# Causal attention whose steps run on over the halves of a sequence, with its score mask made by contraction rows and a select; final normalisation in 16 pieces

### Which function is being tuned?

```python
def attention(x, W_kqv, m):                      # x [8, 1024, 256]
    k, q, v = split(x @ W_kqv, 3)                # 16 heads of 16
    score = q @ k.T / sqrt(256) + m[head] * (key - query)
    score = where(key <= query, score, -inf)
    return softmax(score) @ v

x = layernorm(x + linear_attention(x))
x = layernorm(x + spectral_ffn(x))
x = layernorm(x + attention(x, W_kqv, m))
x = layernorm(x + attention_and_moe(x))          # 8 experts, top 2
```

### What does the change do?

The halves are now one row of 384 steps with no drain between them; the row maxima are 19 steps ahead, four in each step; the product with the values comes two steps behind the scores instead of one, and the transposed output three steps behind. The mask of the scores that go to the exponential is no longer a matmul: contraction rows 111 to 126 of the operands hold 16 rows by which all blocks of 8 keys that lie wholly after or before the right place get -1e30 (one is the padding row), the diagonal 128 columns are a matmul of 128 rows, the other columns one of 111 rows, and behind the exponential GpSimd sets what is left above the diagonal to zero with one select of four heads by 128 columns in place. The mask matmul of the row maxima stays. Loads of the residual and stores of the result go by half sequences. The final normalisation works in 16 pieces of 512 rows, four consecutive rows to a partition, with six loads ahead, scaled in place, and with stores on the SyncE queue. The tick semaphores go from all stages. Lines of the reworked bookkeeping (the operand loads of SyncE, the wrappers of the numbering) are left out here.

```diff
...
                 sp.wait_ge(h_done.sem, h_done.at(i, NPAIR - 1))
-                sp.sem_inc(ticks.sem, 1)
                 if more_x:
...
-    MAX_UNITS = [[(hd, t, kc) for hd in range(g * G, g * G + G) for t in range(NT) for kc in range(1 + (t >= 4))]
-                 for g in range(2)]
-    NM = len(MAX_UNITS[0])
-    def ring_uses(more):
-        steps, n = [], 0
-        for k in range(NS + 2):
-            gaps = [[] for _ in range(5)]
-            if more:
-                for gap in range(MAX_COUNTS[k]):
-                    gaps[gap].append(("max", n))
-                    n += 1
-            if k == 1:
-                gaps[0].insert(0, ("guard", 0, 1))
-            if k == 14 and more:
-                gaps[0].insert(0, ("guard", 1, 0))
-            if k >= 2 and STEPS[k - 2][2] == 4 * STEPS[k - 2][1] + 3:
-                gaps[2].insert(0, ("out", STEPS[k - 2][0] * 2 + STEPS[k - 2][1]))
-            steps.append(gaps)
-        return steps
-    MAX_COUNTS = [4] * (NS - 2) + [2] * 4
-    RING_USES = [ring_uses(more) for more in (False, True)]
-    PROLOGUE_ORDER = [("max", n) for n in range(2 * NM)]
-    PROLOGUE_ORDER.insert(NM + 1, ("guard", 1, 0))
-    ORDER = [[use for gaps in steps for gap in gaps for use in gap] for steps in RING_USES]
-    PROLOGUE_USES, USES = len(PROLOGUE_ORDER), len(ORDER[1])
-    assert USES % 3 == 0
+    HALVES = 2 * N
+    K_STEPS = HALVES * NS
+    GROUP_STEPS = NS // 2
+    GROUPS = 2 * HALVES
+    UNITS = [(hd, t, kc) for hd in range(G) for t in range(NT) for kc in range(1 + (t >= 4))]
+    NM = len(UNITS)
+    assert NM == 4 * GROUP_STEPS
+    LEAD = 7
+    LAST = K_STEPS + 10
+    def step_of(k):
+        return STEPS[k % NS]
+    def is_diagonal(k):
+        g, c, j = step_of(k)
+        return j >= 4 * c
+    def output_of(k):
+        if not 0 <= k < K_STEPS:
+            return None
+        g, c, j = step_of(k)
+        return k // NS * 4 + g * 2 + c if j == 4 * c + 3 else None
+    def ring_uses(k):
+        gaps = [[] for _ in range(4)]
+        n = k + LEAD + GROUP_STEPS
+        if n // GROUP_STEPS < GROUPS:
+            for gap in range(4):
+                gaps[gap].append(("max", n // GROUP_STEPS, n % GROUP_STEPS * 4 + gap))
+        if (k + LEAD) % GROUP_STEPS == 0 and 0 < (k + LEAD) // GROUP_STEPS < GROUPS:
+            gaps[1].insert(0, ("guard", (k + LEAD) // GROUP_STEPS))
+        if output_of(k - 3) is not None:
+            gaps[2].insert(0, ("out", output_of(k - 3)))
+        return gaps
+    AHEAD = [use for k in range(-LEAD - GROUP_STEPS, 0) for gap in ring_uses(k) for use in gap]
+    AHEAD.insert(NM + 2, ("guard", 0))
+    RING = {use: at for at, use in enumerate(
+        AHEAD + [use for k in range(LAST) for gap in ring_uses(k) for use in gap])}
+    DIAGONAL = {k: n for n, k in enumerate(k for k in range(K_STEPS) if is_diagonal(k))}
...
-            def scores(i, half, k, head):
-                g, c, j = STEPS[k]
+            def ring_use(use):
+                if use[0] == "max":
+                    row_max(use[1], use[2])
+                elif use[0] == "guard":
+                    turn_guard(use[1])
+                else:
+                    turn_output(use[1])
+            def scores(k, head):
+                g, c, j = step_of(k)
+                h = k // NS
                 lo, n = width(c, j)
                 pair, hh = head // 2, head % 2
                 hd = g * G + head
-                diagonal = j >= 4 * c
-                if k % 12 == 0 and head == 0:
-                    pe.wait_ge(guard_in[g].sem, guard_in[g].at(i, half))
-                bank = s_bank[pair]
-                if hh == 0:
-                    pe.wait_ge(exp_done.sem, exp_done.at(i, (half * NS + k - 1) * 2 + pair))
-                mm = pe.matmul(bank[:, hh, 0:n], aug["k"][half][0:ROWS, hd, j * P:j * P + P],
-                               aug["q"][half][0:ROWS, hd, lo:lo + n], start=True, stop=not diagonal)
-                if diagonal:
-                    mm = pe.matmul(bank[:, hh, 0:P], eye_b[:, :], mask[:, 1, :], start=False, stop=True)
+                if k % GROUP_STEPS == 0 and head == 0:
+                    pe.wait_ge(guard_in[g].sem, guard_in[g].at(h))
+                if hh == 0 and k >= 1:
+                    pe.wait_ge(exp_done.sem, exp_done.at(k - 1, pair))
+                keys, queries = aug["k"][h % 2][:, hd, j * P:j * P + P], aug["q"][h % 2][:, hd, lo:lo + n]
+                past = 0
+                if is_diagonal(k):
+                    past = P
+                    mm = pe.matmul(s_bank[pair][:, hh, 0:P], keys, queries[:, 0:P], start=True, stop=True)
+                if past < n:
+                    mm = pe.matmul(s_bank[pair][:, hh, past:n], keys[0:ROWS], queries[0:ROWS, past:n], start=True,
+                                   stop=True)
                 if hh == 1:
                     mm.then_inc(s_ready.sem, 1)
-            def values(i, half, k):
-                g, c, j = STEPS[k]
+            def values(k):
+                g, c, j = step_of(k)
+                h = k // NS
                 lo, n = width(c, j)
-                if k == 0:
-                    pe.wait_ge(v_in.sem, v_in.at(i, half))
-                pe.wait_ge(exp_done.sem, exp_done.at(i, (half * NS + k) * 2 + 1))
-                if j == 0:
-                    pe.wait_ge(ot_copied.sem, ot_copied.at(i, half * 4 + g * 2 + c - 1))
+                out = h * 4 + g * 2 + c
+                if k % NS == 0:
+                    pe.wait_ge(v_in[h % 2].sem, v_in[h % 2].at(h // 2))
+                if is_diagonal(k):
+                    pe.wait_ge(masked.sem, masked.at(DIAGONAL[k]))
+                else:
+                    pe.wait_ge(exp_done.sem, exp_done.at(k, 1))
+                if j == 0 and out >= 1:
+                    pe.wait_ge(ot_copied.sem, ot_copied.at(out - 1))
                 for hh in range(G):
-                    mm = pe.matmul(av_bank[hh * VW:hh * VW + VW, lo - 512 * c:512], v[half][:, j, g * G + hh, :],
+                    mm = pe.matmul(av_bank[hh * VW:hh * VW + VW, lo - 512 * c:512], v[h % 2][:, j, g * G + hh, :],
                                    pt[:, k % 3, hh, 0:n], start=(j == 0), stop=(j == 4 * c + 3))
                 mm.then_inc(av_done.sem, 1)
...
+            for use in AHEAD:
+                ring_use(use)
+            for k in range(K_STEPS + 3):
+                for gap, uses in enumerate(ring_uses(k)):
+                    if k < K_STEPS:
+                        scores(k, gap)
+                    for use in uses:
+                        ring_use(use)
+                if 2 <= k < K_STEPS + 2:
+                    values(k - 2)
...
+            for k in range(K_STEPS + 2):
+                if k < K_STEPS:
+                    g, c, j = step_of(k)
+                    lo, n = width(c, j)
+                    for pair in range(2):
+                        act.wait_ge(s_ready.sem, s_ready.at(k, pair))
+                        if pair == 0 and k >= 3:
+                            act.wait_ge(av_done.sem, av_done.at(k - 3))
+                        act.activation(pt[:, k % 3, 2 * pair:2 * pair + 2, 0:n], s_bank[pair][:, :, 0:n],
+                                       ACT.Exp).then_inc(exp_done.sem, 1)
+                out = output_of(k - 2)
+                if out is not None:
+                    act.wait_ge(av_done.sem, av_done.at(k - 2))
+                    if out >= 1:
+                        act.wait_ge(att_done.sem, att_done.at(out - 1))
+                    act.activation(ot[:, :], av_bank[:, :], ACT.Copy).then_inc(ot_copied.sem, 1)
...
+            for use in AHEAD:
+                ring_use(use)
+            for k in range(LAST):
+                for uses in ring_uses(k):
+                    for use in uses:
+                        ring_use(use)
+                for c in range(2):
+                    if k >= 44 + 8 * c and (k - 44 - 8 * c) % (2 * NS) == 0:
+                        statistics((k - 44 - 8 * c) // (2 * NS), c)
...
+            def mask_diagonal(k):
+                tile = pt[:, k % 3, :, 0:P]
+                pool.wait_ge(exp_done.sem, exp_done.at(k, 1))
+                pool.affine_select(tile, tile, pattern=[[0, G], [1, P]], base=0, channel_multiplier=-1,
+                                   compare_op=ALU.is_ge, fill=0.0).then_inc(masked.sem, 1)
...
+            split_guard(0)
+            for k in range(LAST):
+                if k < K_STEPS and is_diagonal(k):
+                    mask_diagonal(k)
+                if (k + LEAD) % GROUP_STEPS == 0 and (k + LEAD) // GROUP_STEPS < GROUPS:
+                    split_guard((k + LEAD) // GROUP_STEPS)
+                if output_of(k - 3) is not None:
+                    add_residual(output_of(k - 3))
+                for c in range(2):
+                    if k >= 45 + 8 * c and (k - 45 - 8 * c) % (2 * NS) < 4 and (k - 45 - 8 * c) // (2 * NS) < N:
+                        i, t = (k - 45 - 8 * c) // (2 * NS), (k - 45 - 8 * c) % (2 * NS)
```

(129 more changed lines are left out.)

411 lines of the change are left out of this document (124 added, 287 removed).

### What did one profiled run look like?

How to read it: one execution, slowest core, us unless ns; L and a number is a source line. 1 busy time by engine, 2 the same in 40 slices (tenths; PEclk the granted TensorE clock), 3 DMA queues, 4 the chain that set the end, 5 groups by cost and what they waited for, 6 DMA issues and landing times. The chain is left out here.

```text
span 3540.5 us, 49706 instructions
## 1 busy us (share of the span) xinstructions
PE 2932.8 (83%) x17796; PEld 1914.5 (54%) x17796; DVE 2553.1 (72%) x5175; ACT 1362.5 (38%) x2077; POOL 1295.0 (37%) x1288
## 2 busy tenths in 40 slices
PE   5887878689999999999956777534799999999990
PEld 3454444334444444444423545433699999999980
DVE  4788888498788788788717999958666666666643
ACT  2544444246556556555553444310112211221113
POOL 0233222300220220220226887803455555555532
PEclk8999999869999999999977776655899999999995
DMA  2223223354444444444211221220333343333226
GB/s 81 95 95 107 95 104 116 135 91 68 86 80 79 81 84 80 79 83 83 56 50 35 82 84 61 72 73 21 89 71 58 58 70 70 57 59 69 48 28 193
DMA packets 211086, 276.67 MB, mean 78 GB/s; under 512 B 38873, under 2 KB 170586, under 8 KB 207416
## 3 DMA queue, kind: packets, MB, share of 16 engines
q1 hardware_dynamic: 169624, 214.11, 24.3%
q0 software_dynamic: 32896, 51.01, 8.7%
q10 hardware_dynamic: 8320, 8.39, 0.7%
HBM read 164.04 MB, written 109.40 MB: 77 GB/s over the span
## 5 line engine op out<-in xcount | busy, mean ns | idle before, releaser
L1032 DVE TENSOR_REDUCE b_cmax<-b_ring 128x1 f32<-128x512 f32 (+3 forms) x1536 | 773.1, 552 | 178.6 <-PE b_ring L899 139.0
L1011 ACT ACTIVATE b_pt<-b_s 128x1024 f32<-128x1024 f32 (+3 forms) x768 | 607.6, 811 | 439.4 <-PE b_s L934 333.4
L899 PE MATMUL b_ring<-b_aug_k,b_aug_q 108*128 108x512 bf16 (+3 forms) x1536 | 513.5, 343 | 57.2 <-DVE b_aug_k L1118 25.8
L931 PE MATMUL b_s<-b_aug_q,b_aug_k 111*128 111x512 bf16 (+3 forms) x1536 | 496.0, 332 | 2.7 <-ACT b_pt L1011 2.5
L2254 ACT ACTIVATE e_hid<-e_h 128x512 f32<-128x512 f32 x320 | 192.0, 600 | 754.8 <-PE e_h L2212 719.8
L2171 POOL DMA_INDIRECT d_rows_all<-e_out,e_row x160 | 283.5, 1772 | 264.6 <-DVE e_out L2316 228.0
L2226 PE MATMUL e_o<-e_w_high,e_hid_high 128*128 128x256 f32 x1280 | 362.0, 283 | 0.0
L2226 PE MATMUL e_o<-e_w_low,e_hid_high 128*128 128x256 f32 x1280 | 361.6, 283 | 0.0
L2226 PE MATMUL e_o<-e_w_high,e_hid_low 128*128 128x256 f32 x1280 | 358.9, 280 | 0.0
L949 PE MATMUL b_av<-b_pt,b_v 128*32 128x512 f32 (+3 forms) x3072 | 329.6, 501 | 0.0
L1153 POOL TENSOR_TENSOR b_h<-b_xs,b_att 128x256 f32<-128x256 f32 x64 | 46.7, 729 | 763.3 <-DVEq L1058 710.0
(11 more groups left out here) (239 smaller groups left out, 5715.6 us busy)
## 6 DMA issues: line engine op xcount, KB each, us to landing
d_split<-a_parts SPq DMA_DIRECT2D x64, 384.0 KB, 2.6
b_aug_q<-d_split SPq DMA_DIRECT2D x192, 128.0 KB, 4.7
b_aug_k<-d_split SPq DMA_DIRECT2D x192, 128.0 KB, 7.3
d_v<-a_vs SPq DMA_DIRECT2D x8, 2048.0 KB, 6.4
b_v<-d_v SPq DMA_DIRECT2D x16, 1024.0 KB, 5.0
e_w_full<-in_w SPq DMA_DIRECT2D x16, 1024.0 KB, 5.8
a_xt<-in_xT SPq DMA_DIRECT2D x8, 1024.0 KB, 7.3
a_xs<-in_x SPq DMA_DIRECT2D x8, 1024.0 KB, 5.4
```

The source lines that it names most:

```text
L899: mm = pe.matmul(bank[:, 0:n_keys], q[0:SCORE_ROWS, hd, t * P:t * P + P], k[0:SCORE_ROWS, hd, 512 * kc:512 * kc + n_keys], start=True, sto ...
L931: mm = pe.matmul(bank[:, hh, 0:n], aug["k"][half][0:ROWS, hd, j * P:j * P + P], aug["q"][half][0:ROWS, hd, lo:lo + n], start=True, stop=no ...
L1011: act.activation(pt[:, k % 3, 2 * pair:2 * pair + 2, 0:n], s_bank[pair][:, :, 0:n], ACT.Exp).then_inc(exp_done.sem, 1)
L1032: dve.tensor_reduce(cmax[:, g, hd % G, t, kc:kc + 1], ring_bank[at % 3][:, 0:n_keys], AX.X, ALU.max).then_inc(ring_read.sem, 1)
```

### What were the times without the change?

| | before |
|---|---|
| median of three runs | 3546.99 us |
| the profiled execution | 3542.3 us, span 3540.5 us |
| PE / DVE / ACT / POOL busy | 83% / 72% / 38% / 37% |
| causal attention, first row maximum to last store | about 722 to 1832 us |
| ... of it 1200 to 1400 us: PE, DVE, ACT, POOL busy | 195.8, 160.0, 120.1, 30.3 us, granted clock 0.99 |
| final normalisation, first load to the end | 3458 to 3540.5 us |

### What was predicted before the run?

In causal attention TensorE was taken to run nearly without a gap, VectorE next. The sum was 3547 - 66 (attention) + 5 (select) - 22 (final normalisation) = 3464 us, placed at 3462, range 3420 to 3505.

### Faster or slower?

The edit saved 3.0% of the run time.

The changed kernel takes 3441.76 us in the median (3440.28 to 3443.56, four runs) against 3548.26 us before (3542.47 to 3550.38, four runs here): 0.9703 of it, interval 0.9686 to 0.9719. That is 106 us less where 85 were forecast. The profiled execution has a span of 3441.6 us against 3540.5, so the two traces show 99 of them.

The account below looks back on a forecast made before the run.

Parts of the forecast that it names:

- The forecast of attention: Causal attention: masks, drain between halves and stage's ends out, -66 us; selects in, +5 us.
- The masks: Causal attention: 1024 mask matmuls of 128 columns go, 56 us in all, counted as 2 us a half, 32 us.
- The drain between halves: Causal attention: removing the drain saves 33.4 - 31.8 = 1.6 us at each of 15 borders, 24 us.
- The second step of distance: Causal attention: values two steps behind, about 5 us, hide most of the select's wait; no gain of its own counted.
- The select: Causal attention: 256 selects come on GpSimd, estimated 1.5 to 2.4 us each, mostly hidden; 5 us allowed.
- The rival of a slower kernel: Causal attention: select takes 4 us, GpSimd sets the pace at about 73 us a half, about 3650 us; chance of slower 0.05.
- The ends of the stage: Causal attention: fewer maxima ahead of the first scores and a result stored in two parts give some 10 us.
- The final normalisation: Last stage, 82 us from first load: 52 us of DMA at full share, some 8 to fill, about 60 us, -22 us.
- The tick semaphores: All stages: removing the ticks is worth nothing that the prediction can see.

### Why the prediction held, and which of its terms were off

**The cause of the result.** The kernel went from 3548.26 to 3441.76 us, 0.9703 of it. Two stages made it: causal attention lost 63 us (1102.6 to 1039.6 in the traces), the final normalisation 34 (82.2 to 48.4). In attention a row maximum takes 0.55 us before and after; what went is work of TensorE, waits, and falls of TensorE's clock. With one thing undone at a time in the changed kernel, attention grew by 27.8 us (the mask of the scores as a matmul again, without the select), by 19.3 us (each of the halves drained in full before the next one's first scores) and by 10.5 us (the values one step behind the scores). Each of these is shown by its run. Together they are 57.6 us, by the half 1.95 + 1.31 + 0.63 = 3.89 us against the 66.81 - 62.95 = 3.86 us between the two kernels. That this fits so well is in part luck, for the three don't add up where the time was lost.

**What no run undid: the start of a sequence.** Measured between the first exponentials of groups of 12 steps, a quiet group of the kernel before, one with neither a drain nor statistics in it, takes 31.81 us and one of the changed kernel 30.94. But each of the seven groups that open a new sequence took 35.3 to 36.7 us before, 4.0 more than a quiet one in the mean, and takes 32.38 now, 1.4 more: some 18 of the 63 us. The first step of such a group takes 5.4 to 6.0 us before and 2.18 us after, and 1.9 to 2.4 us in each of the three kernels with one thing undone, so none of them brings this part back. One such start in the kernel before (start us, length us), and windows with PE, PEld, DVE, ACT and POOL busy, clock, DMA share, GB/s:

```profile
1035.48 1.40 DVE L1065 BATCH_NORM_STATS2 b_st<-b_h 128x6 f32<-128x256 f32 x4 [0.99 <-POOL b_h L1153]
1037.57 0.56 PE L899 MATMUL b_ring<-b_aug_k,b_aug_q 108*128 108x512 bf16 x1 [2.35 <-DVE b_cmax L1032]
1039.76 0.81 ACT L1011 ACTIVATE b_pt<-b_s 128x768 f32<-128x768 f32 x1 [3.48 <-PE b_s L934]
...
1037.70:1041.10 3.40, 3.40 (x16) 1.90 (x15) 2.69 (x7) 0.81 (x1) 3.10 (x4) 0.50 0.87 278
```

Right behind the drain VectorE waits 0.99 us for GpSimd's last residual sum of the old sequence, takes the statistics, and only then goes on with the row maxima; TensorE stands 2.35 us for a bank of the ring. Then the granted clock is 0.50, the level of 1.2 GHz, for 3.4 us. All seven starts have this wait of 2.35 us and this fall (twice for 6.8 us). In the changed kernel the same statistics come 12 us into the new sequence, without a wait for GpSimd; TensorE stands 1.27 us at that place, and its granted clock is 1.00 in the mean over the row of steps (0.99 over the same 900 us before):

```profile
800.00:1700.00 900.00, 870.65 (x7334) 396.11 (x7332) 750.90 (x1654) 562.10 (x743) 309.13 (x483) 1.00 0.45 83
```

No run put the statistics back to their old place, so this part is read from the traces and not shown by an experiment. In turn a quiet group differs by only 0.87 us between the two kernels, where the mask undone alone makes 1.00 and the second step of distance some 0.2. So the parts lean on each other, and the 63 us can't be split among them by adding.

**Direction and range** held: 3462 us was forecast in a range of 3420 to 3505, 85 us less; 106 came. The forecast of attention, 66 less 5 = 61 us against 63, is close partly by luck: it took the drain and the stage's ends too high and had nothing for the distance of the values and for the starts of the sequences. Term by term:

- *The masks: 32 us forecast, less 5 for the select; the two together measured 27.8.* 1024 matmuls of 128 columns went. They were priced at 0.055 us each, by how little shorter they are than matmuls of 512 columns (0.22 against 0.38 us) and not by their own 222 ns, and the 56 us then cut to 32, as VectorE's four maxima of 0.55 us set the pace in narrow steps. What came out of both cuts is right; in the trace the mask matmuls put back take up time in which TensorE stood for the maxima (its weight loads for the ring wait 35.4 us in 900 in place of 53.0). The Trainium skill, in "TensorE: Matmul & The Clock Gate", section "Wait — 56ns, not 53.3ns?", has 55.6 ns from start to start of such matmuls at 2.4 GHz. By that rule, the trace agrees: at a granted clock of 1.00, TensorE's matmuls of 128 columns start 0.05 to 0.06 us apart (a score at 1131.14 us and the next matmul at 1131.20).
- *The drain between halves: 24 us forecast, 19.3 measured in the changed kernel.* The forecast took it from the difference of two neighbouring groups (33.4 and 31.8 us). The size was nearly right, the sample was weak: in the changed kernel, which has no drain, the same two places read 31.8 and 32.4 us. Over the whole stage the half takes 66.81 us, not the 65.2 of the two groups: the sample had no start of a sequence in it. The drain is a chain and not work: last product, ScalarE's copy of the output, its transposition, the first scores, the first exponential. Making only the last products ahead of the next scores cost 3.9 us; the copy and the transposition in the chain brought the 19.3.
- *The second step of distance: counted as nothing, 10.5 us measured.* The prediction saw it only as what hides the select. It is worth 0.63 us a half beside that, for TensorE waited for the select only 2.6 us in all with it and 4.2 us without. Some 3 of the 10.5 us are two falls of the granted clock to 0.50, each for 3.4 us; for the rest the trace offers a wait of TensorE for the guard's maximum, 9.9 us in 900, which is gone with the second step, but no run tells that it is the cost.
- *The start of a sequence: counted as nothing, some 18 us by the traces.* The forecast held a half to be two groups of 31.8 and 33.4 us and had no term for the wait of 2.35 us and the fallen clock that came once a sequence.
- *The select: 5 us allowed, 2.6 to be seen.* Its time of 1.5 to 2.4 us was drawn from GpSimd's normalisation of 256 columns, 1.22 us, an operation with two operands a row. It took 0.635 us for 512. The rival of a slower kernel, a select of 4 us that makes GpSimd set the pace, was far off: in the changed kernel GpSimd is busy 309 of 900 us.
- *The ends of the stage: 10 us forecast, 6 measured.* From the first row maximum to the first exponential it takes 38.6 us in place of 48.3; from the last step's first exponential to the last statistics 10 in place of 6.
- *The final normalisation: 22 us forecast, 34 measured. This is the term that was mis-sized.* The step that failed is the division of 232 GB/s by a DMA share of 0.72, which gave 322 GB/s as the most that the queues could do, so 52 us for 16.8 MB and 60 us for the stage. With six loads ahead the queues moved 418 GB/s, and still 385 GB/s, at a share of 1.09, when the runs were put back to 1 KB. So the share at a part load doesn't scale up to the rate at a full one; another stretch of the kernel before, 3480 to 3490 us, has 297 GB/s at 0.85. The deeper row of loads is 8.7 us of the gain: with four loads ahead, the same 2 MB in flight as the two buffers of before, the stage took 57.1 us, with six 48.4 (47.0 to 48.4 over the runs with this stage). The other 25 us (82.2 to 57.1) lie in smaller pieces, scaling in place, the longer runs (2 to 3 us) and the order of the stores, and these were not told apart. Before, loads waited for the scaling of a large buffer, so that the stage alternated between the two.

The Trainium skill, in "DMA: Bandwidth & Descriptors", section "Where 436 GB/s comes from", puts the ceiling of the fabric at 435 GB/s and that between HBM and SBUF at about 358, which it works out as a core's half of a stack's 716 GB/s. This kernel runs on one core, and its trace goes to 418 GB/s over 20 us with loads and stores mixed; the measurement decides, and it lies above the second figure and under the first.

The tick semaphores were held to be worth nothing: no run took them out alone, but the stages whose only edit they were started at the same time or took as long as before (first row maximum at 721.96 and 721.47 us; from the end of attention to the final stage 1634 and 1632 us). The first row maximum lies between 717.4 and 723.0 us in the kernels that share these stages, so an effect under some 5 us wouldn't be seen.

What stays open: how much of attention's gain is the moved statistics, which wait the second step of distance takes away, and the parts of the 25 us in the final stage.

### What carries over to other kernels?

Where one stage holds a ring, a score and a product in one in-order queue, price a removed matmul by its start-to-start and then cut it by the next engine's pace, here to a half. Read the length of a stretch from a marker over the whole stage, and look at the granted clock at every place where a loop turns over: here the group that opens a sequence, with a wait and a fallen clock in it, took 4.0 us more than a quiet one, and the two neighbouring groups that were read held none. When single effects add up to the whole, compare them place by place before calling them separate. When a product is moved by a step, move with it everything that frees its bank: values one step nearer with the copy left in its old place cost 110 us, with the copy moved 10.5. And before a DMA-bound stage is priced from a rate at part load, look for the wait that keeps the queues from being full; depth of loads moved this stage by 9 us where longer runs moved it by 2 to 3.

### What did the runs show of the hardware?

- In the kernel before, TensorE's granted clock was 0.50 for 3.4 or 6.8 us after each of seven waits of 2.35 us, and a matmul of 128 columns took 0.31 us in place of 0.22. In the changed kernel, whose longest wait of a matmul between 800 and 1700 us is 1.3 us, it stayed at 1.00.
- GpSimd's select in place on 128 partitions x 512 float32 took 0.635 us (256 of them), less than its two-operand normalisation of 256 columns at 1.22 us.
- Loads and stores between HBM and SBUF in pieces of 512 KB, six ahead, moved 418 GB/s with runs of 4 KB and 385 GB/s with runs of 1 KB, at DMA shares of 1.02 and 1.09.
